# Residual sum taken by one VectorE operation out of the accumulator, its mean added in the last norm; query projection first in two slots

## What was changed

ScalarE and GpSimd no longer touch the output projection's tile after rstd is known. VectorE computes x1 = tile * rstd + x1 out of the bank, two operations of 128x256 per "wo" tile, at the start of slot 6. The term nmr of that norm, one number per row, is not added to x1: the second norm does not depend on it, and GpSimd adds it to the last norm's nmr with one small operation per pair of row tiles. The statistics of the first half of x1 stay at the end of slot 6, those of the second half in slot 7; GpSimd's rstd for the first moves from the end of slot 6 to slot 7 ahead of its items, for the second behind them. In slots 5 and 9 the query projection goes ahead of "wo" and of "up".

```diff
--- before.py
+++ after.py
@@ -60,11 +60,11 @@
     2: [(OLD, ("down", 3)), (NOW, rope("q", 1, 3))],
     3: [(NOW, rope("q", 2, 0)), (NOW, rope("k", 2))],
     4: [(LAST, ("ot", 0)), (LAST, ("ot", 1)), (NOW, rope("q", 2, 1))],
-    5: [(LAST, ("wo", 0)), (LAST, ("wo", 1)), (NOW, rope("q", 2, 2))],
+    5: [(NOW, rope("q", 2, 2)), (LAST, ("wo", 0)), (LAST, ("wo", 1))],
     6: [(NOW, rope("q", 2, 3))],
     7: [(NOW, rope("q", 3, 0)), (NOW, rope("k", 3))],
     8: [(NOW, rope("q", 3, 1)), (LAST, ("xa", 0)), (LAST, ("xa", 1))],
-    9: [(LAST, ("up", 0)), (LAST, ("up", 1)), (NOW, rope("q", 3, 2))],
+    9: [(NOW, rope("q", 3, 2)), (LAST, ("up", 0)), (LAST, ("up", 1))],
     10: [(LAST, ("up", 2)), (LAST, ("up", 3)), (NOW, rope("q", 3, 3)), (NEXT, ("xn", 0))],
     11: [(NEXT, ("xn", 1)), (LAST, ("down", 0)), (NEXT, rope("q", 0, 0))],
     12: [(LAST, ("down", 1)), (NEXT, rope("q", 0, 1)), (NEXT, rope("k", 0))],
@@ -234,9 +234,8 @@
         ln_step = [sem(f"ln{i}_steps") for i in range(4)]
         rstd_done = [sem(f"ln{i}_rstd") for i in range(4)]
         shift_done = {i: sem(f"ln{i}_shift") for i in (1, 2, 3)}
+        y_shift = sem("network_shift")
         xn_done = sem("x_normalised")
-        z_done = sem("attention_normalised")
-        x1_done = sem("x1_done")
         x1n_done = sem("x1_normalised")
         x2h_done = sem("hidden_high_done")
         x2l_done = sem("hidden_low_done")
@@ -810,11 +809,6 @@
                         act.wait_ge(v_part[1], seq * 192 + 128 + 64 * half)
                     nc.scalar.activation(value_parts(c)[1][0], ps[:, 0:256].rearrange("p (t g d) -> p t g d", g=NG, d=DV),
                                          ACT.Copy).then_inc(high["vw"], 1)
-                elif kind == "wo":
-                    act.wait_ge(shift_done[1], count(c, label, "wo", n))
-                    for i in range(2):
-                        e = normalise(1, zn[:, 2 * n + i, :], ps[:, i * D:(i + 1) * D], 2 * n + i)
-                    e.then_inc(taken["wo"], 1)
                 elif kind == "up":
                     if n >= 2:
                         act.wait_ge(x2l_done, count(c, label, kind, n - 2))
@@ -862,8 +856,8 @@
                             if kind == "down" and k % 2:
                                 normalise_y(c, label, k // 2)
 
-                    for plan in sorted(slots[n], key=lambda plan: plan[0][1] == ("wo", 1)):
-                        if plan[0][1][0] != "down":
+                    for plan in slots[n]:
+                        if plan[0][1][0] not in ("down", "wo"):
                             item(c, plan, half, seq)
                     if body == FIRST and n in after_slot:
                         split_weight(after_slot[n])
@@ -881,9 +875,9 @@
             prob_high(NC - 1, SLOTS - 1)
             for plan in epilogue:
                 kind, n = plan[0][1]
-                if (kind, n) == ("wo", 1):
+                if (kind, n) == ("xa", 0):
                     normalise_x1(NC, 0)
-                if kind != "down":
+                if kind not in ("down", "wo"):
                     item(NC, plan)
                 if (kind, n) == ("xa", 0):
                     normalise_x1(NC, 1)
@@ -973,8 +967,20 @@
                 parts, src = hidden_parts(n)
                 V.tensor_tensor(parts[1], src, parts[0], ALU.subtract).then_inc(x2l_done, 1)
 
+            def residual(c, f, plan):
+
+
+                (label, (kind, n)), bank, _ = plan
+                dve.wait_ge(ld_x1[f], c * 16 + 16 * (label + 1))
+                held(dve, rstd_done[1], count(c, label, "wo", f))
+                for i in range(2):
+                    t = 2 * f + i
+                    e = V.scalar_tensor_tensor(x1[:, t, :], ring[bank][:, i * D:(i + 1) * D], rstd[:, 1, t:t + 1],
+                                               x1[:, t, :], ALU.mult, ALU.add)
+                e.then_inc(taken["wo"], 1)
+
             def stats_x1(c, f):
-                dve.wait_ge(x1_done, c * 2 + (2 * LAST + f + 1))
+                dve.wait_ge(taken["wo"], count(c, LAST, "wo", f))
                 ln_stats(2, [x1[:, 2 * f + i, :] for i in range(2)], 2 * f, c * (2 * LN) + (2 * LAST + f) * LN)
 
             def split_weight(name):
@@ -1100,6 +1106,10 @@
                         dequant(0)
                     if body == FIRST and n == 10:
                         dequant(1)
+                    if n == 6 and body != FIRST:
+                        for plan in slots[5]:
+                            if plan[0][1][0] == "wo":
+                                residual(c, plan[0][1][1], plan)
                     items(c, slots[n], half, seq)
                     if body == FIRST and n in after_slot:
                         split_weight(after_slot[n])
@@ -1131,13 +1141,13 @@
             for i, plan in enumerate(epilogue):
+                item(NC, plan)
                 if plan[0][1] == ("wo", 1):
-                    stats_x1(NC, 0)
-                item(NC, plan)
+                    for f in range(2):
+                        residual(NC, f, epilogue[i - 1 + f])
+                        stats_x1(NC, f)
                 if plan[0][1][0] == "up":
                     hidden_low(NC, *plan[0])
-                if plan[0][1] == ("xa", 0):
-                    stats_x1(NC, 1)
                 if plan[0][1] in (("down", 2), ("down", 3)):
 
                     n = plan[0][1][1] - 2
@@ -1163,19 +1173,17 @@
                     parts, src = hidden_parts(n)
                     G.tensor_tensor(parts[1], src, parts[0], ALU.subtract).then_inc(x2l_done, 1)
                 elif kind == "down" and n % 2:
-                    power(3, n - 1, 2, c * 2 + (2 * label + n // 2))
+                    f = n // 2
+                    power(3, n - 1, 2, c * 2 + (2 * label + f))
+
+                    held(pool, y_shift, c * 2 + (2 * label + f + 1))
+                    pool.wait_ge(shift_done[1], count(c, label, "wo", f))
+                    G.tensor_tensor(nmr[:, 3, 2 * f:2 * f + 2], nmr[:, 3, 2 * f:2 * f + 2], nmr[:, 1, 2 * f:2 * f + 2],
+                                    ALU.add).then_inc(shift_done[3], 1)
                 elif kind == "vw":
                     split_values(c, label)
                 elif kind == "wo":
                     power(1, 2 * n, 2, count(c, label, kind, n - 1))
-
-            def residual(c, plan):
-
-                label, (kind, n) = plan[0]
-                pool.wait_ge(ld_x1[n], c * 16 + 16 * (label + 1))
-                pool.wait_ge(taken["wo"], count(c, label, kind, n))
-                G.tensor_tensor(x1[:, 2 * n:2 * n + 2, :], x1[:, 2 * n:2 * n + 2, :], zn[:, 2 * n:2 * n + 2, :],
-                                ALU.add).then_inc(x1_done, 1)
 
             def power(i, t0, n, before):
 
@@ -1186,7 +1194,7 @@
                 if i in shift_done:
                     pool.wait_ge(rstd_done[i], before + 1)
                     G.tensor_tensor(nmr[:, i, t0:t0 + n], minus_mean[:, i, t0:t0 + n], rstd[:, i, t0:t0 + n], ALU.mult
-                                    ).then_inc(shift_done[i], 1)
+                                    ).then_inc(y_shift if i == 3 else shift_done[i], 1)
 
             def power_x(c, label):
                 power(0, 0, 4, c + label)
@@ -1234,14 +1242,11 @@
                     if n == 2 and body != FINAL:
                         power_x(c, NEXT)
                     if n == 7 and body != FIRST:
-                        power_x1(c, 1)
+                        power_x1(c, 0)
                     for plan in slots[n]:
                         item(c, plan, half)
-                    if n == 6 and body != FIRST:
-                        power_x1(c, 0)
-                    for plan in slots[n]:
-                        if plan[0][1][0] == "wo":
-                            residual(c, plan)
+                    if n == 7 and body != FIRST:
+                        power_x1(c, 1)
 
             pool.wait_ge(zeroed, 1)
             power_x(-1, NEXT)
@@ -1252,9 +1257,9 @@
                 kind, n = plan[0][1]
                 if kind != "up":
                     item(NC, plan)
-                if kind == "wo":
-                    residual(NC, plan)
-                    power_x1(NC, n)
+                if (kind, n) == ("wo", 1):
+                    power_x1(NC, 0)
+                    power_x1(NC, 1)
 
 
 def constants():
```

## The program it belongs to

```
x  = x + layernorm(attention(layernorm(x)))   # 16 query heads of 128, 4 key heads, values of 16, rotary embedding,
                                              # window of 64 keys and the first 32 keys
x  = x + layernorm(ffn(layernorm(x)))         # 256 -> 1024 -> relu -> 256, 4-bit weights with scales and a low-rank part
layernorm(v) = (v - mean(v)) / sqrt(var(v) + 1e-5)
```

## The kernel as it stood

| | before |
|---|---|
| time, median of 3 runs | 865.94 us (865.91 to 866.72) |
| the profiled execution | 867.13 us, span 865.3 us, granted clock 0.954 |
| busy: PE, PEld | 750.1 us (87%), 660.6 us (76%) |
| busy: DVE, ACT, POOL | 600.8 us (69%), 553.5 us (64%), 467.1 us (54%) |
| chain that ended last | PE 52%, ACT 18%, DVE 14%, issue 9%, POOL 3% |

### One profiled run, no edit

One profiled execution on the slowest core, in us unless ns is written; L12 is line 12 of the kernel. 1 busy time (PEld: TensorE's weight loads), 2 busy tenths in 40 slices (PEclk: granted clock), 3 DMA queues, 4 the chain that ended last, 5 costly groups with the idle time before them and its releaser, 6 DMA issues.

```text
span 865.3 us, 17857 instructions
## 1 busy us (share of the span) xinstructions
PE 750.1 (87%) x5922; PEld 660.6 (76%) x5922; DVE 600.8 (69%) x1289; ACT 553.5 (64%) x1274; POOL 467.1 (54%) x443
## 2 busy tenths in 40 slices
PE   4668779879997999979997999989998999799566
PEld 3456668769886989769786889778886989689456
DVE  5467457875787768776687768876787676875444
ACT  4455547675866866776767776776767676684232
POOL 2344423675657745775567654774667554774121
PEclk9879989999999999999999999999999999999678
DMA  6241201300232112200232122200341113100100
GB/s 210 54 119 27 69 27 29 78 14 1 58 76 51 22 48 46 63 14 1 64 77 47 22 49 58 50 14 1 66 106 18 16 25 69 38 14 14 48 1 25
DMA packets 133517, 39.63 MB, mean 46 GB/s; under 512 B 117392, under 2 KB 131616, under 8 KB 133424
## 3 DMA queue, kind: packets, MB, share of 16 engines
q1 hardware_dynamic: 133424, 38.44, 19.9%
HBM read 15.11 MB, written 4.19 MB: 22 GB/s over the span
## 4 chain that ended last, share of the span: by engine, by line
PE 52%; ACT 18%; DVE 14%; issue 9%; POOL 3%; DMA 2%; SPq 2%; ACTq 0%; DVEq 0%; POOLq 0%
PE ring L580 37%; PE ps_s L543 7%; ACT turned L798 5%; ACT prob L772 4%; ACT turned L797 3%; PE ps_t L553 3%; ACT scratch L839 3%; DVE nmax L900 3%; DVE qrot L1019 2%; DVE st L945 2%; DVE p_l L904 1%; POOL rstd L1184 1%; DMA xa<-in_L_attn_x 1%; ACT p_h L779 1%; PE ps_v L569 1%
## 5 line engine op out<-in xcount | busy, mean ns | idle before, releaser
L1159 POOL TENSOR_TENSOR turned<-turned,cs 128x512 f32<-128x512 f32 x160 | 205.5, 1292 | 169.3 <-ACT turned L798 169.0
L772 ACT ACTIVATE prob<-ps_s,nmax 128x128 f32<-128x128 f32 x512 | 146.3, 370 | 104.3 <-DVE nmax L900 104.0
L1019 DVE TENSOR_TENSOR qrot<-ring,cs 128x512 f32<-128x512 f32 x128 | 88.3, 690 | 100.0 <-ACT turned L798 99.1
L797 ACT ACTIVATE turned<-ring 64x512 f32<-64x512 f32 x160 | 95.2, 595 | 88.6 <-PE ring L580 85.4
L543 PE MATMUL ps_s<-kall,qrot 128*128 128x128 f32 x1024 | 144.7, 285 | 0.0
L543 PEld LDWEIGHTS ps_s<-kall,qrot 128*128 128x128 f32 x1024 | 128.9, 196 | 0.5
L580 PE MATMUL ring<-xt_h,wq_h 128*128 128x512 f32 x256 | 110.5, 431 | 5.7 <-DVE xt_l L1039 4.0
L1184 POOL TENSOR_TENSOR rstd<-vareps,minus_half 128x2 f32<-128x2 f32 (+1 forms) x56 | 42.2, 753 | 122.5 <-DVE vareps L955 122.4
L1164 POOL TENSOR_TENSOR x_l<-scratch,x_h 128x512 fp32r<-128x512 f32 x56 | 71.9, 1285 | 60.0 <-DVE x_h L1051 60.0
L580 PE MATMUL ring<-xt_l,wq_h 128*128 128x512 f32 x256 | 103.8, 405 | 0.0
L580 PE MATMUL ring<-xt_h,wq_l 128*128 128x512 f32 x256 | 103.4, 404 | 0.0
(11 more groups left out here) (113 smaller groups left out, 1739.6 us busy)
## 6 DMA issues: line engine op xcount, KB each, us to landing
kall<-kall SPq DMA_DIRECT2D x160, 64.0 KB, 2.3
vwin<-vnat SPq DMA_DIRECT2D x144, 38.2 KB, 1.9
xa<-in_L_attn_x SPq DMA_DIRECT2D x8, 512.0 KB, 4.3
scratch<-in_L_attn_x SPq DMA_DIRECT2D x16, 256.0 KB, 2.9
out<-scratch SPq DMA_DIRECT2D x16, 256.0 KB, 2.1
scratch<-in_L_attn_wq SPq DMA_DIRECT2D x4, 512.0 KB, 4.6
oall<-oall SPq DMA_DIRECT2D x14, 128.0 KB, 2.4
cs<-in_tables SPq DMA_DIRECT2D x2, 512.0 KB, 6.9
```

Source lines behind the costliest of these rows:

```text
L772: e = nc.scalar.activation(prob[:, n % 2, k, :], ps_s[n % 2][:, k, :], ACT.Exp, bias=nmax[:, n % 2, k:k + 1])
L797: nc.scalar.activation(turned[0:64, n % 2, :], ps[64:128, :], ACT.Copy)
L1019: V.tensor_tensor(rotated(n), in_blocks(tile, ring[bank][:, :]), in_blocks(tile, cs[:, (half + label) % 2, 0, :]), ALU.mult).then_inc(take ...
L1159: G.tensor_tensor(turned[:, n % 2, :], turned[:, n % 2, :], cs[:, (half + label) % 2, 1, :], ALU.mult).then_inc(sin_done, 1)
```

## A guess before measuring

TensorE was taken to bound the kernel over most of a chunk, except slots 5 to 8. Net gains of 3 to 5 us per chunk, times seven 21 to 35 us, were taken as 28 us: 838 us, range 828 to 851.

## On the chip

Run time went up by 1.2%.

The changed kernel takes 878.18 us (median; 874.24 to 879.74), the kernel before 866.33 us: ratio 1.0122, 95% interval 1.0091 to 1.0153. It is slower by 1.2%, where 3% faster was forecast.

What follows compares the result with a forecast made beforehand.

Steps and rivals of the forecast that it cites:

- the two costs that the sum held: About 1 us per chunk of ScalarE waiting for GpSimd's later rstd; 0.3 us at the epilogue's end for the added GpSimd operation.
- the late rstd: Slot 7: ScalarE now waits for GpSimd's later rstd of x1's second half, losing about 1 us per chunk.
- the small addition: End of the epilogue: the added GpSimd operation was to lose 0.3 us.
- rotation earlier, so slot 8 earlier: Group 2's last query tile rotated some 3 us earlier on GpSimd, gaining 1.5 to 2.9 us per chunk at slot 8.
- slow matmuls: Scores behind slot 8's wait, 1.92 us against 0.95 elsewhere: up to 1 us per chunk to be gained.
- The waits themselves: Slots 5 and 9: split-input waits covered, gaining some 1.5 and 0.7 us per chunk; slot 8's scores started 2.89 us late.
- The new VectorE sums: Four added operations per chunk, about 0.42 us each, 1.7 us, ahead of the last query tile's cosines, in similar VectorE idle time.
- strongest way to slower: VectorE operations and later rstd still delay rotation and slot 8's transposes; two more us per chunk lost: 872 us; slower 0.04.
- The epilogue: Epilogue gains about 2 us, less 0.3 us at its end for the added GpSimd operation.

## Looking back

### Why the prediction was wrong

The forecast was 838 us, 28 us faster, with chances of 0.94 for faster. Measured: 878.18 against 866.33 us, 1.2% slower. Three parts make up the 40 us between 838 and 878. About 28 us are gain that did not come: 35 us were forecast ahead of the two costs that the sum held, and with both costs taken out 7 were measured. About 6 us are the late rstd (13 us instead of 7), and about 6 the small addition (6 instead of 0.3).

**The main cause of the loss is the place of one GpSimd step, rstd of 0.7 us with its nmr of 0.2 us.** The change computes rstd for the second half of x1 behind GpSimd's rotary products of slot 7 instead of ahead of them. In the trace its input is ready at 476.37 us and it starts at 479.10, behind 2.50 us of products. ScalarE, in program order, waits for it, and TensorE's transposes in slot 8 wait for ScalarE. With this step put back ahead of the products, and all else as changed, the kernel took 865.11 us beside 868.22 us for the kernel before (ratio 0.9970): 1.5%, or 13 us, from one place. The mirror shows the same: the kernel before with only this step moved behind the products took 876.97 us beside 865.32 us (1.0137). The prediction named it, with about 1 us a chunk; it is 13 us over seven chunks, 1.9 us each. The price of about 1 us is that of ScalarE's wait (1.21 us in the trace). Behind ScalarE stand the transposes, which wait 1.64 us, the split of the normalised x1 for "up", and slower matmuls: TensorE's clock was granted at 0.72 between 479.0 and 485.2 us. How the 1.9 us divide among these was not measured.

**A second cost was not in the sum, but for 0.3 us at the very end.** The small addition in the last norm takes 0.20 us, but it moves GpSimd's large operations of slot 3 against VectorE's normalisation of x. VectorE's four operations then take 4.27 to 5.41 us in five chunks where they took 2.92 to 3.00 us, 29.3 - 19.4 = 9.9 us in all, and slots 3 and 4 grow from 64.5 to 75.2 us over the seven chunks. With the addition left out the kernel took 872.81 us beside 868.22 us (1.0056 instead of 1.0122); the kernel before with just such an addition took 875.07 us beside 868.22 us (1.0072). So it costs 0.7%, 6 us. The prediction priced the operation at the end of the kernel alone; slot 3 is not in its sum.

**The step that failed is "rotation earlier, so slot 8 earlier": 1.5 to 2.9 us a chunk, and up to 1 us of slow matmuls, were counted as won.** The waits themselves did shrink about as forecast. Those of the output projection and of "up" for their split inputs fell from 19.3 to 3.7 us. The wait ahead of slot 8's scores fell from 2.89 to 1.11 us (chunk 4), and the scores became fast (1.92 to 1.05 us). But slot 8 has a second input. Its transposes need the norm of x1, which comes out of the same VectorE and ScalarE queues. Before the change it came just ahead of TensorE: in chunk 4 it was ready at 476.03 us and the transposes began at 476.68, 4.6 us behind the scores (472.11), and in two of seven chunks they waited 0.2 us. A TensorE that comes earlier waits there instead. Even with both costs taken out, 1.73 and 0.33 us of waiting for that norm remain in a chunk, and the kernel gains 0.9% (858.72 beside 865.32 us), 7 us. Over seven chunks of that trace slots 5 and 9 fall from 104.4 to 91.9 us, but slots 7 and 8 rise from 96.0 to 99.1: at slot 8 nothing was won.

Two things on the way to that norm were not priced against it. The new VectorE sums, 1.65 us a chunk (forecast 1.7), were held to fall into idle time of VectorE, but in chunk 4 of the changed kernel it runs from 464.02 to 476.37 us with no gap over 0.2 us, and the sums are on the chain to the norm; counted from the start of slot 7 in chunk 4 it is ready after 13.6 us with both costs taken out, where it took 12.4 before. That they are the reason is read from the chain and not shown by a run. The second is the new order of slot 5. VectorE's statistics of the output projection now stand behind the cosines of the query projection. In chunk 4 the rotation ahead of slot 8 starts 5.7 us into slot 7, where it started after 7.1: 1.4 us earlier, and 3 were forecast. With the output projection first again in slot 5, and all else as changed, it starts after 3.5 us, and slots 7 and 8 take 94.0 us instead of 105.8. So part of what the order wins in slot 5 is paid for behind it.

**What was said of the other side.** The prediction's strongest way to slower had the added VectorE work and the later rstd turn every gain into a new wait, and lose two more us per chunk; it named 872 us, and slower had a chance of 0.04 in all. Part of this came true: the later rstd does hold the transposes, and with it put back the kernel is faster than before by 0.3%, VectorE's sums and all. The chance was far too low for a cost that the prediction itself had put on the path.

**What came out even, and what is open.** With the output projection first again in slot 5 and all else as changed the kernel took 878.08 us, as against 878.18: what slots 7 and 8 win is lost in slots 3, 4, 5 and 9. The old order together with the early rstd was not tried. The epilogue gained 1.3 us (64.2 to 62.9 us behind the last scores), of 1.7 forecast. Slot 9's order alone was not tried, nor the VectorE sums without the reorder.

### What to carry to other kernels

When a wait goes, look for the next input of the same engine and ask when that one arrives; the gain is at most the distance between the two, not the length of the wait, and less where the change makes the next input later too. A small operation in an in-order queue has two prices: who waits for it where it now stands, and which large operations of that engine it moves against those of another. Both are read from the timelines of the engines involved, slot by slot, and the busy share says nothing about either.

### What the runs showed of the hardware

VectorE's 128x256 float32 subtract-and-multiply from SBUF to SBUF (TENSOR_SCALAR) takes 0.40 us at the shortest. Beside GpSimd's TENSOR_TENSOR operations on 128x512, about 1.3 us each, four of them took 5.41 us, each 1.35 to 1.48 us (the kernel before with the small addition): one operation of VectorE per operation of GpSimd, as if each had to wait for the other to end. In chunk 4 of the changed kernel, 4.30 us, three took 1.36 to 1.43 us and one 0.40 us. The VectorE sum out of an accumulator bank, with one input in SBUF, ran at 471 ns. The Trainium skill, page "SBUF — State Buffer", section "SBUF: two separate sides", has this, for some kinds of VectorE operation, as an exclusive lock on a port pair that the two engines share, taken for a whole instruction, "not a bandwidth split"; the steps of one GpSimd operation agree with that.

The granted clock of TensorE behind slot 8's waits (columns: stretch, us, busy us of each engine, PEclk, DMA share, GB/s), first in the changed kernel, chunk 4, then in the kernel without the addition and with rstd early, chunks 4 and 5:

```profile
479.00:485.20 6.20, 4.56 (x31) 4.25 (x32) 3.11 (x7) 4.99 (x12) 3.40 (x5) 0.72 0.08 12
```
```profile
471.20:477.50 6.30, 5.66 (x45) 4.79 (x46) 4.54 (x9) 5.26 (x13) 4.64 (x4) 1.00 0.22 34
...
566.60:572.90 6.30, 6.30 (x46) 5.96 (x45) 4.58 (x9) 5.33 (x14) 2.89 (x3) 0.80 0.28 42
```

Behind waits of 1.73 and 1.64 us the clock is at its lower level, 1.2 GHz, for part of the stretch (a mean of 0.72), and eight score matmuls take 2.02 us, where the same eight take 1.11 us in chunk 4 of the second kernel. With waits of 1.73 and 0.33 us in chunk 4 it stays at 2.4 GHz, but with waits of 1.72 and 0.33 us in chunk 5 of the same run it falls all the same. So a wait of this size can cost more than its own length, and whether it does is not settled by the wait alone; what decides it is left open.
